# VectorE finishes the softmax row sums that GpSimd begins; the ones matmul moves 512 columns a head instead of 896

### What is the reference?

```python
scores = jnp.einsum('bqhd,bkhd->bhqk', Qn, K) * SCALE
scores = scores + k_bonus.transpose(0, 2, 1)[:, :, None, :]
causal = jnp.triu(jnp.ones((t, t), dtype=bool), k=1)
scores = jnp.where(causal[None, None], -jnp.inf, scores)
attn = jax.nn.softmax(scores, axis=-1)
out = jnp.einsum('bhqk,bkhv->bqhv', attn, V).reshape(b, t, N_HEADS * D_VALUE)
return out @ W_out.T
```

### What does the change do?

GpSimd's part stays as it is. A new function `sums` on VectorE adds the first 256 live columns of key block 2 to the last 256 columns of `first_two`, and then key block 3 to its last 128 columns. It runs for every head, in a fixed place in the order of VectorE. `denominators` now waits for VectorE's semaphore (`all_summed`) instead of GpSimd's, and multiplies the ones only with the first 128 columns of key block 0 and with `first_two`.

```diff
         def denominators(pe, te, s, p):
 
-            pe.wait_ge(S["summed"], HG * s + 2 * p + 2)
+            pe.wait_ge(S["all_summed"], HG * s + 2 * p + 2)
             if 2 * s + p > 0:
                 pe.wait_ge(S["den_used"], 2 * s + p)
-            for n in range(4):
+            for n in range(2):
                 for i in range(2):
                     g = 2 * p + i
-                    at, src = ((0, probs[:, g, 0:P]), (P, first_two[:, g, :]),
-                               (2 * P, probs[:, g, BLK[2]:BLK[2] + 2 * P]),
-                               (3 * P, probs[:, g, BLK[3]:BLK[3] + P]))[n]
+                    at, src = ((0, probs[:, g, 0:P]), (P, first_two[:, g, :]))[n]
                     last = te.matmul(DNB[DV * i:DV * (i + 1), at:at + src.shape[1]], ones[:, 0:DV], src,
-                                     start=(n == 0), stop=(n == 4 - 1))
+                                     start=(n == 0), stop=(n == 1))
             last.then_inc(S["denned"], 1)
...
+            def sums(s, g):
+                dve.wait_ge(S["summed"], HG * s + g + 1)
+                ve.tensor_tensor(first_two[:, g, P:3 * P], first_two[:, g, P:3 * P],
+                                 probs[:, g, BLK[2]:BLK[2] + 2 * P], ALU.add)
+                ve.drain()
+                ve.tensor_tensor(first_two[:, g, 2 * P:3 * P], first_two[:, g, 2 * P:3 * P],
+                                 probs[:, g, BLK[3]:BLK[3] + P], ALU.add).then_inc(S["all_summed"], 1)
...
             def step(s, first=False, final=False, after=None, before=None, part=None):
+                sums(s, 0)
+                sums(s, 1)
                 if not final:
                     operands(s + 1)
                 norm(s, 0, first)
+                sums(s, 2)
                 if after is not None:
                     add(after)
                 if before is not None:
                     normalise_early(before, part, rows_of[0])
+                sums(s, 3)
                 norm(s, 1, first)
```

More of the change, by code:

```diff
@@ L159, in hybrid_block_kernel @@
             k_cleared k_parts k_placed
-            turned operands scored expd masked summed denned den_used normed outed added
+            turned operands scored expd masked summed all_summed denned den_used normed outed added
             x_static x_turned x_copied x_kept f_scored picked counted gated mapped routed scattered
```

### What did one profiled run look like?

The page is one execution under the profiler, slowest core; times in us unless marked ns, Lnnn a source line. Parts: engine busy times, 40 slices in busy tenths (PEclk is TensorE's granted clock), DMA queues, the critical chain, the costliest instruction groups (busy, mean ns, idle before and its releaser), DMA issues.

```text
span 800.3 us, 14877 instructions
## 1 busy us (share of the span) xinstructions
PE 605.2 (76%) x3758; PEld 358.1 (45%) x3759; DVE 469.2 (59%) x1557; ACT 276.5 (35%) x721; POOL 336.6 (42%) x534
## 2 busy tenths in 40 slices
PE   3665439999999999946869993668667439599990
PEld 2232114555555555543535662335345435355660
DVE  7888852435546445455636663555667656356662
ACT  1654312444444444222324552334321113235550
POOL 5455424555555555406724554112111007624451
PEclk9988656999999999966969997689876558889996
DMA  8996000000000000002222224000000003122216
GB/s 301 168 118 18 0 0 1 1 1 2 1 1 1 1 2 1 1 0 78 71 54 70 70 63 129 0 2 2 1 1 2 0 10 101 52 61 66 70 56 171
DMA packets 55744, 34.96 MB, mean 44 GB/s; under 512 B 15249, under 2 KB 52753, under 8 KB 55441
## 3 DMA queue, kind: packets, MB, share of 16 engines
q1 hardware_dynamic: 51088, 24.82, 15.8%
q0 software_dynamic: 4608, 9.54, 3.8%
HBM read 16.25 MB, written 15.95 MB: 40 GB/s over the span
## 4 chain that ended last, share of the span: by engine, by line
PE 53%; DVE 22%; POOL 8%; issue 8%; DVEq 3%; DMA 3%; SPq 1%; ACT 1%; POOLq 0%; ACTq 0%
PE bank L574 10%; PE bank L984 10%; POOL slot_rows L895 7%; PE bank L588 7%; PE bank L563 5%; PE bank L598 4%; PE bank L998 4%; PE bank L1326 2%; PE bank L991 2%; PE bank L979 2%; DVE nt L194 1%; DVE nt L192 1%; PE bank L1310 1%; DMA qks<-results 1%; PE bank L1364 1%
## 5 line engine op out<-in xcount | busy, mean ns | idle before, releaser
L639 ACT ACTIVATE probs<-bank 128x512 f32<-128x512 f32 (+1 forms) x192 | 87.1, 526 | 145.8 <-PE bank L563 143.3
L984 PE MATMUL bank<-wff,big 128*128 (+1 forms) x224 | 130.1, 665 | 0.2
L906 POOL DMA_INDIRECT results<-big,home x80 | 76.6, 957 | 95.7 <-DVE home L1089 87.9
L659 POOL TENSOR_SCALAR_AFFINE_SELECT probs<-probs 128x128 f32<-128x128 f32 (+1 forms) x192 | 59.1, 330 | 97.1 <-ACT probs L639 96.8
L574 PE MATMUL bank<-probs,big 128*64 128x256 f32 (+3 forms) x512 | 86.2, 460 | 1.0 <-POOL probs L659 1.0
L1038 ACT ACTIVATE big<-bank,big 128x256 f32<-128x256 f32 x80 | 38.0, 475 | 98.6 <-PE bank L984 98.6
L998 PE MATMUL bank<-wfo,big 128*128 (+1 forms) x448 | 69.4, 277 | 2.6 <-ACT big L1049 1.6
L664 POOL TENSOR_TENSOR first_two<-probs 128x384 f32<-128x384 f32 x64 | 63.9, 999 | 10.5 <-issue 10.5
L1068 DVE COPY big<-big 128x2 f32<-128x2 f32 x112 | 22.8, 204 | 71.4 <-PE bank L979 71.1
L979 PE MATMUL bank<-cst,big 128*128 128x128 f32 x112 | 34.3, 306 | 38.8 <-DMA big<-slot_rows 20.5
L1281 POOL TENSOR_SCALAR_AFFINE_SELECT big<-big 128x512 f32<-128x512 f32 x32 | 19.7, 639 | 98.0 <-ACT big L1418 98.0
(11 more groups left out here) (220 smaller groups left out, 1106.0 us busy)
## 6 DMA issues: line engine op xcount, KB each, us to landing
big<-slot_rows SPq DMA_DIRECT2D x80, 65.5 KB
slot_rows<-zrow SPq DMA_DIRECT2D x2, 2600.0 KB, 31.3
qks<-results SPq DMA_DIRECT2D x16, 256.0 KB, 4.9
wff<-in_ffn_in SPq DMA_DIRECT2D x1, 2304.0 KB, 12.9
results<-big,home POOLq DMA_INDIRECT x80, 2.2
wfo<-in_ffn_out SPq DMA_DIRECT2D x1, 1152.0 KB, 12.6
big<-big SPq DMA_DIRECT2D x16, 65.5 KB
big<-qks SPq DMA_DIRECT2D x16, 65.5 KB
```

The source lines that it names most:

```text
L639: se.activation(probs[:, g, 512 * c:512 * c + WIDTH[c]], SB[c][:, 0:WIDTH[c]], ACT.Exp).then_inc(S["expd"], 1)
L659: last = ge.affine_select(out=blk, in_=blk, compare_op=ALU.is_ge, fill=0.0, base=0, pattern=[[0, n], [1, P]] if n > 1 else [[1, P]], chann ...
L906: nc.gpsimd.indirect_dma_start(yg[f][:, :], bass.IndirectOffsetOnAxis(home[:, k:k + 1], 0), ys[:, k, :], None).then_inc(stored_y[k], 16)
L984: te.matmul(MID[k][:, :], xT[:, k, :], wff[:, w, :], start=True, stop=True)\
```

### What were the times without the change?

| What | Before |
|---|---|
| median of 3 runs | 799.62 us (797.45 to 802.77) |
| the profiled execution's own time | 802.05 us |
| its span | 800.3 us |
| TensorE matmul busy, whole span | 605.2 us (76%) |
| VectorE busy, whole span | 469.2 us (59%) |
| GpSimd busy, whole span | 336.6 us (42%) |
| stretch 200 to 320 us: TensorE busy | 20.00 us of each 20.00 us |
| the same stretch: VectorE busy | 8.12 to 12.51 us of each 20.00 us |
| the same stretch: GpSimd busy | 11.01 to 11.48 us of each 20.00 us |
| granted TensorE clock in it | 1.00 |
| one attention step | 13.44 us (the same instruction at 254.18 and 267.62 us) |
| `denominators` matmuls, first and last start | 128.0 and 337.0 us |

### What was predicted before the run?

The prediction took TensorE to bound the attention; 6.0 us saved in each of four sequences against about 7.2 lost in the last three gave -2.4 us. It forecast 797 us, 8 times in 10 between 788 and 808.

### What happened to the run time?

The edit cost 2.0% of the run time.

The changed kernel takes 815.25 us, the median of 4 runs (814.03 to 821.18), and the kernel before 801.19 us beside it (797.45 to 802.83). The ratio of the means is 1.0197 with a 95% interval of 1.0133 to 1.0261: clearly slower, by about 2%. The profiled execution took 815.24 us, its span 813.4 us.

What follows compares the result with a forecast made beforehand.

Steps and rivals of the forecast that it cites:

- What bounds the kernel: In the attention, between 200 and 320 us, TensorE is busy without a gap at clock 1.00, 13.44 us a step.
- The removed matmuls: Matmuls on key blocks 2 and 3 go from the row sums: 0.75 us a pair of heads, 24 us over 16 steps.
- The waits: TensorE waits for VectorE's last sum behind early layer norm work: about 7.2 us lost in each of the last three sequences.
- 0.5 us more for blocking: Late sums on VectorE fall on times when GpSimd adds and blocks it: 0.5 us more in each of two steps.
- The sum 3 x 1.2 - 6.0 = -2.4 us: Last three sequences each save 6.0 us and lose about 7.2; the first saves 6.0: -2.4 us in all.
- The way to the other side: VectorE's adds wait for GpSimd nearly every step, 0.7 us a half step, 22 us less slack; slower by over 1%: 0.19.

Runs made afterwards that it cites:

- adds with all columns: The changed kernel with VectorE's adds and the new wait, but the matmuls on key blocks 2 and 3 issued too, their result overwritten: 837.75 us, ratio to before 1.0476.

### Why was the prediction wrong?

The main cause of the measured outcome: VectorE's sum of the fourth head stands behind the early layer norm work (and the addition to x), so TensorE, which was busy without a gap, now waits 21.1 us in the attention, and after the waits of 2.0 us and more it runs at clock 0.50. With these waits filled by matmuls of no use the main part of the attention was 10.6 us shorter; from the granted clock in the trace I estimate the whole price of the slow clock there at 12.9 us. With that early work moved behind the attention and all the new adds left in place, the waits fall from 21.1 to 1.4 us and the main part of the attention from 214.5 to 182.7 us, 1.8 us from that of the kernel with only the matmuls taken out, whose row sums lack key blocks 2 and 3. The removed matmuls give back 16.1 us of this part, which is not enough.

- **What bounds the kernel: right.** The prediction took TensorE as the bound, with steps of 13.44 us. With only the matmuls on key blocks 2 and 3 taken out the kernel took 782.4 us instead of 799.1.
- **The removed matmuls: over-sized.** The prediction took 0.75 us a pair of heads, 1.5 us a step, 24 us in all. A step without waits takes 12.34 us after the change (139.44 to 151.78), so it saves 1.10, or 17.6 us in 16 steps. The main part of the attention, which leaves out the first step, is 16.1 us shorter with these matmuls alone taken out. The trace shows where the rest stays. From the start of `denominators` to the projection it is 1.02 us instead of 1.66 (0.64 saved, not 0.75), and in the first half of a step the next matmuls on the values start 1.29 us after the projection instead of 1.09, because TensorE, now ahead, waits for GpSimd's mask.
- **The waits: right.** The forecast was 2.0, 3.3 and 0.9 us where g = 0, 1 and 2, with 0.5 us more for blocking in two of them, 7.2 us a sequence (g is the place of a step in its sequence). Measured were 2.02 three times, 4.03, 4.03 and 3.79, and 0.48, 0.48 and 1.55 us. With one of 0.71 us at the end these are 21.1 us, for a forecast of 21.6. One head's two adds take 0.42 + 0.29 us, estimated at 0.75.
- **The slow clock: left out, and this was the step that failed.** The sum 3 x 1.2 - 6.0 = -2.4 us counted a wait as its length and no more. It took the clock of 1.00 in the profile before for granted, though that came from a TensorE that never paused. After the waits of 2.0 to 4.0 us the granted clock is 0.50, and a projection of 1.16 us takes up to 2.08. With the waits where g = 0 and 1 filled by useless matmuls, and TensorE held up for as long, the clock behind them stayed at 1.00, and the main part of the attention fell by 10.55 us. The trace of the changed kernel puts the whole term at 12.9 us, an estimate (busy time multiplied by what the granted clock lacks to 1.00), where the forecast had nothing.
- **The way to the other side: not this one.** It was named as VectorE's adds being blocked by GpSimd in nearly every step, about 812 us. That is close to the time, but by another mechanism. The median of the 64 larger adds is 0.424 us and the longest 0.994 us, and with the early work away from them the main part of the attention is only 1.8 us longer than without any adds. The Trainium skill, page "SBUF — State Buffer", section "Who interferes with whom", says that a VectorE instruction with two SBUF inputs contends with a GpSimd instruction that reads SBUF, and that the later one blocks. The trace agrees for GpSimd's sums: an add that began at 261.79, during GpSimd's sum of 261.50 to 262.49, took 0.99 us instead of 0.42. While GpSimd cleared a triangle (until 261.34), a two-input operation of VectorE at 261.19 took its usual 0.17 us.

The terms for the main part of the attention: -16.1 (matmuls, measured) + 21.1 (waits, measured) + 12.9 (slow clock, estimated) = +17.9 us, where 214.50 - 196.96 = +17.5 us was measured. The forecast had -24.0 + 21.6 = -2.4 us, with the first step in its 24.0. Of the 19.9 us between forecast and outcome, 12.9 is the slow clock and 7.9 the over-sized saving, less 0.5 for the waits and 0.4 that the three terms leave over. That the sum of the waits came out within 0.5 us is in part luck: where g = 2 the waits were 0.48, 0.48 and 1.55 us for 0.9 each, and the 0.71 us at the end was not in the forecast.

The profiled spans differ by only 13.1 us, since the start of the attention took 3.8 us less. Some 1.3 us of that came with the removed matmuls, since two kernels with the same matmuls and the slower clock there took 25.2 and 25.4 us for it, against 26.6 before and 22.8 with the change. The rest is a matter of when the clock rises there: its granted clock between 116 and 140 us was 0.63 or 0.64 in four of the kernels (before, adds with all columns, sum moved ahead, early work later) and 0.80 or 0.81 in the three others, with and without waits. Each kernel has one trace, so what decides this is not shown.

What stays open: what decides whether a wait near 1.5 us is followed by the slow clock and how long the slow clock lasts, and with it the price of a single wait.

### What carries over to other kernels?

Work taken from a saturated TensorE and given to an engine with spare time must be ready on time; the average load does not tell. Walk through that engine's order of work in every kind of step, the rare ones too, and count how long after the releasing event the new result is there. Here three kinds of step in four were late, by 0.5 to 4 us, and the gain of 1.1 us a step was lost. Price a new gap in TensorE at more than its length: look in the profile for what the clock is after gaps of that size. Here 21.1 us of waits brought an estimated 12.9 us of slow clock. And mind that moving one operation ahead of the long work may only pass the delay to the next: with the fourth sum moved ahead, the waits fell from 21.1 to 8.9 us, and the kernel came out at 800.8 us, the same as before.

### What did the runs show of the hardware?

- TensorE's clock fell to 0.50 (1.2 GHz) after each of the three single waits of 2.02 us in the changed kernel, with TensorE busy at 1.00 before them. In that kernel it did not fall after waits of 0.48, 0.71 and 1.55 us. Near 1.5 us the kernels differ: with the long waits filled it fell after the one left at 1.55 us (ended at 326.83), and with all columns kept it fell after one wait of 1.53 us (ended at 228.35) and not after another (ended at 296.00). And after the 1.63 us ahead of the last projection it fell in the changed kernel (353.94, 1.74 us for the matmuls) and not in the kernel before (339.94, 1.16 us).
- The slow clock lasted unequally long after waits of one length. After the 2.02 us that ended at 184.49 it was back at 1.00 between 190 and 191 us, about 6 us on; after the 2.02 us that ended at 245.21, between 248 and 249 us, about 3.5 us on.
- Matmuls whose results are overwritten, put in the gap, kept the clock behind it at 1.00 and made the kernel faster by 9.3 us (815.25 to 805.94) with more work on the engine that bounds it.
- An operation on VectorE with two inputs of 4 elements a partition took 0.85 us (259.66) instead of 0.17 (261.19, the same line) when it began while GpSimd was adding.
